# Expert outputs written over the expert's own weights, and scatters that begin with the eighth expert

### What does this kernel compute?

```python
h = rmsnorm(layernorm(x))
scores = softmax(h @ gate_w.T);  topk_w, topk_ids = top_k(scores, 4)
buf[expert, pos] = h[tok]                      # (32, 256, 256), sorted by expert
g, u = split(einsum('ech,ehf->ecf', buf, w13)) # 256 -> 2 x 128
eo = einsum('eci,eih->ech', silu(g) * u, w2)   # 128 -> 256
routed[tok] += eo[expert, pos] * flat_w        # sum of a token's 4 outputs
out = x + residual + routed + shared
```

### What was edited?

VectorE copies an expert's output over that expert's own gate and up weights, so there are 32 buffers in place of eight, and the copies wait for no earlier scatter. The gathered rows, the sums and the partial sums move to the arrays of the down weights, of the context, of the input and of the normalised rows. The last rows of all experts are stored by one DMA after the last expert, not by eight. A scatter waits until its expert is copied and, in addition, until eight experts are.

```diff
+HELD = 8
...
-        w13_flat = w13_all[:, :, :, :, :].rearrange("p e h a f -> p (e h a f)")
...
-        yo_home = (v_all, x_all)
-        yo = [home[:, 2 * q:2 * q + 2, :] for home in yo_home for q in range(YB // 2)]
-        G = w13_flat[:, 0:B * K * C].rearrange("p (b k c) -> p b k c", b=B, k=K)
...
+        yo = [w13_all[:, e].rearrange("p h a f -> p (h a f)").rearrange("p (a c) -> p a c", a=2) for e in range(E)]
+        G = w2_all[:, :, :].rearrange("p (b k) c -> p b k c", b=B)
+        res = v_all
+        part = x_all[:, 0:2 * (K - 1), :].rearrange("p (n k) c -> p n k c", n=2)
+        pool_part = n_row[:, :, :].rearrange("p b c -> p (b c)")[:, 0:(K - 1) * C].rearrange("p (k c) -> p k c", k=K - 1)
...
-                if e % 4 == 0 and e:
-                    store_last(e // 4 - 1)
-            store_last(E // 4 - 1)
+            sp.wait_ge(s["f_yo"], E)
+            sp.dma_start(last_rows.rearrange("(o e) c -> o e c", o=1),
+                         w13_all[P - 1:P, :, 1].rearrange("p e a f -> p e (a f)")).then_inc(last_stored, 16)
...
             def scatter_out(e, q):
-                pool.wait_ge(s["f_yo"], e + 1)
+                pool.wait_ge(s["f_yo"], max(e + 1, HELD))
                 for a in range(2):
                     pool.indirect_dma_start(rows_out, bass.IndirectOffsetOnAxis(ap=pick_idx[:, e, a:a + 1], axis=0),
-                                            yo[q][:, a, :], None, bounds_check=PICKS - 1, oob_is_err=False)\
+                                            yo[e][:, a, :], None, bounds_check=PICKS - 1, oob_is_err=False)\
                         .then_inc(row_out[q], 16)
...
-            def rows_out_to_sbuf(e, q, n):
+            def rows_out_to_sbuf(e):
                 dve.wait_ge(s["f_y"], e + 1)
-                if n:
-                    dve.wait_ge(row_out[q], 32 * n)
-                    if q % 4 == 0:
-                        dve.wait_ge(last_stored[q // 4], 16 * n)
-                dve.tensor_copy(yo[q], FY[q % 2]).then_inc(s["f_yo"], 1)
+                dve.tensor_copy(yo[e], FY[e % 2]).then_inc(s["f_yo"], 1)
```

More of the change, by code:

```diff
@@ L180, in xattn_moe @@
         gathered = [sem(f"gathered{b}") for b in range(B + 1)]
-        last_stored = [sem(f"last_stored{m}") for m in range(2)]
+        last_stored = sem("last_stored")
         zeroed = [sem(f"zeroed{a}") for a in range(2)]
@@ L239, in load_rows @@
                     .then_inc(xg_in[e % XB], 16)
[L241 to L245, removed]
             for b in range(B):
@@ L279, in _ @@
             sp.wait_ge(out_done, 16 * len(mine))
-            for m in range(2):
-                sp.wait_ge(last_stored[m], 16 * E // YB)
+            sp.wait_ge(last_stored, 16)
         @block.gpsimd
@@ L357, in _ @@
             with pool.If(flag != 0):
-                for m in range(2):
-                    pool.wait_ge(last_stored[m], 16 * E // YB)
+                pool.wait_ge(last_stored, 16)
                 for m in range(B * K):
@@ L750, in _ @@
                 if e:
-                    rows_out_to_sbuf(e - 1, (e - 1) % YB, (e - 1) // YB)
+                    rows_out_to_sbuf(e - 1)
                 if e + AHEAD < E:
                     picks_of_slots(e + AHEAD)
-            rows_out_to_sbuf(E - 1, YB - 1, E // YB - 1)
+            rows_out_to_sbuf(E - 1)
             dve.wait_ge(s["sh_b"], B // 2)
```

### Where does the old version spend its time?

The page is one execution under the profiler, slowest core; times in us unless marked ns, Lnnn a source line. Parts: engine busy times, 40 slices in busy tenths (PEclk is TensorE's granted clock), DMA queues, the critical chain, the costliest instruction groups (busy, mean ns, idle before and its releaser), DMA issues.

```text
span 203.5 us, 2768 instructions
## 1 busy us (share of the span) xinstructions
PE 126.4 (62%) x707; PEld 109.2 (54%) x707; DVE 122.1 (60%) x386; ACT 86.6 (43%) x254; POOL 115.9 (57%) x145
## 2 busy tenths in 40 slices
PE   1223587788676397389999999999999810000000
PEld 0112466687665375268998899999899700000000
DVE  2578899999963434204776558768576710016980
ACT  4234777766656500124564347556465300004500
POOL 7130116888877771001777777777777777705830
PEclk9999999555755558759999999999999985555555
DMA  5999999999999999662464747474731111169820
GB/s 147 351 351 340 340 338 341 373 372 378 368 380 372 373 376 326 200 236 74 141 191 119 206 132 200 119 237 117 224 107 47 54 54 52 51 226 374 336 82 26
DMA packets 39886, 46.45 MB, mean 228 GB/s; under 512 B 4201, under 2 KB 36661, under 8 KB 39868
## 3 DMA queue, kind: packets, MB, share of 16 engines
q1 hardware_dynamic: 34816, 37.30, 56.9%
q0 software_dynamic: 4608, 8.54, 12.0%
q10 hardware_dynamic: 444, 0.40, 0.6%
HBM read 27.95 MB, written 22.45 MB: 248 GB/s over the span
## 4 chain that ended last, share of the span: by engine, by line
PE 29%; POOL 24%; issue 18%; DVE 13%; DMA 11%; ACT 1%; SPq 1%; POOLq 0%
PE bank L882 14%; POOL rows_in L332 12%; POOL rows_out L345 10%; PE bank L896 6%; DVE w_all L770 6%; PE bank L873 5%; DMA w_all<-rows_out 3%; DMA x_all<-in_x_dram 3%; DMA rows_in<-n_row,slot_all 3%; POOL rs L322 2%; DVE S L565 2%; DMA xg<-rows_in 1%; DMA rows_out<-x_all,pick_idx 1%; DVE st L524 1%; PE bank L840 1%
## 5 line engine op out<-in xcount | busy, mean ns | idle before, releaser
L882 PE MATMUL bank<-xT,w_all 128*128 128x128 f32 (+1 forms) x256 | 47.5, 329 | 0.5 <-ACT xT L486 0.5
L345 POOL DMA_INDIRECT rows_out<-v_all,pick_idx x32 | 31.4, 980 | 21.6 <-DVE v_all L744 12.8
L486 ACT ACTIVATE xT<-bank,cols 128x256 f32<-128x256 f32 x64 | 26.9, 471 | 35.6 <-PE bank L873 35.5
L882 PEld LDWEIGHTS bank<-xT,w_all 128*128 128x128 f32 x256 | 38.7, 195 | 3.7 <-issue 1.1
L332 POOL DMA_INDIRECT rows_in<-n_row,slot_all x32 | 32.3, 1010 | 9.1 <-issue 8.8
L345 POOL DMA_INDIRECT rows_out<-x_all,pick_idx x32 | 31.1, 973 | 9.8 <-issue 9.2
L736 DVE TENSOR_TENSOR act_t<-sg,bank 128x256 f32<-128x256 f32 x32 | 13.5, 421 | 25.6 <-ACT sg L491 25.6
L896 PE MATMUL bank<-w_all,act_t 128*128 128x256 f32 x92 | 25.2, 381 | 0.6 <-DVE act_t L736 0.6
L873 PE MATMUL bank<-ident,xg 128*128 128x128 f32 x128 | 20.1, 284 | 4.8 <-DMA xg<-rows_in 4.8
L873 PEld LDWEIGHTS bank<-ident,xg 128*128 128x128 f32 x128 | 16.7, 147 | 8.5 <-DMA xg<-rows_in 5.2
L491 ACT ACTIVATE sg<-bank 128x256 f32<-128x256 f32 x32 | 12.3, 384 | 16.9 <-PE bank L882 16.0
(11 more groups left out here) (112 smaller groups left out, 206.7 us busy)
## 6 DMA issues: line engine op xcount, KB each, us to landing
w_all<-in_L_ffn_w_dram SPq DMA_DIRECT2D x12, 1024.0 KB, 14.9
rows_in<-xT SPq DMA_DIRECT2D x32, 264.0 KB, 5.9
xg<-rows_in SPq DMA_DIRECT2D x32, 264.0 KB, 3.5
w_all<-rows_out SPq DMA_DIRECT2D x7, 512.0 KB, 7.2
x_all<-in_x_dram SPq DMA_DIRECT2D x1, 768.0 KB, 6.2
v_all<-in_ctx_dram SPq DMA_DIRECT2D x1, 768.0 KB, 7.8
out_dram<-w_all SPq DMA_DIRECT2D x5, 128.0 KB, 1.7
rows_in<-n_row,slot_all POOLq DMA_INDIRECT x32, 5.8
```

What stands on the lines that cost most here:

```text
L345: pool.indirect_dma_start(rows_out, bass.IndirectOffsetOnAxis(ap=pick_idx[:, e, a:a + 1], axis=0), yo[q][:, a, :], None, bounds_check=PICK ...
L486: last = act.activation(xT[:, j, h, :], FX[j][:, h, :], ACT.Copy, scale=nw[:, h:h + 1])
L882: last = nc.tensor.matmul(FG[j][:, a, 0:slots], w13_all[:, e, h, a, :], xT[:, j, h, 0:slots], start=(h == 0), stop=(h == HC - 1))
```

### How fast was the old version?

| | before |
|---|---|
| median of 3 runs (lowest to highest) | 205.55 us (204.31 to 205.84) |
| the profiled execution: its own time, its span | 205.48 us, 203.5 us |
| TensorE busy | 126.4 us (62%) |
| VectorE busy | 122.1 us (60%) |
| GpSimd busy | 115.9 us (57%) |
| ScalarE busy | 86.6 us (43%) |
| chain that ended last, scatters of outputs (L345) | 10% of the span |
| chain that ended last, issue | 18% of the span |

### What happened to the run time?

Change in run time: +8.0%.

The changed kernel takes 221.49 us, the median of 10 runs (219.75 to 222.83), against 205.33 us before (10 runs, 204.29 to 207.68): a ratio of 1.080, with a 95% interval of 1.076 to 1.084. That is 16.2 us more. The profiled execution took 220.75 us, its span is 218.9 us. The hold, in all that follows, is the added condition that no scatter of outputs starts before eight experts are copied.

What follows compares the result with a forecast made beforehand. The prediction took GpSimd's 64 scatters, one every 1.28 us, to bound the kernel where the change acts. Starting them at the eighth copy added 15.9 us to 205.55 us, giving 221.4 us, between 219.5 and 223.0 us.

Steps and rivals of the forecast that it cites:

- What bounds the kernel there: In the experts' stretch, GpSimd's 64 scatters set the pace: every 1.28 us, 0.97 us work and 0.30 us gap.
- The price of the hold: Before the first scatter: it needs the eighth copy, at 110.31 us, instead of the first, at 94.16 us.
- Nothing absorbs it: From first to last scatter: nearly back to back, so the last starts near 192.6 us, 16.0 us later.
- The freed buffers: At VectorE's copies: removing their waits on earlier scatters gains nothing, since the copies wait for TensorE alone.
- The other side: Between scatters: the 0.30 us gap vanishes with eight outputs in stock, 19 us back, about 202 us; faster by over 1%: 0.03.
- The first scatter: At the start of GpSimd's scatters: 1.51 us after the eighth copy's start, at 111.82 us.
- The stretch behind the last scatter: At the kernel's end: the tail of gathers and sums keeps its length, only moving to other buffers.
- the prediction's rows: Over the whole kernel: last scatter near 192.6 us, 16.0 us later; the sum was 205.55 + 15.9 = 221.4 us.

### Why was the prediction right?

The main cause of the 16.2 us is the hold: GpSimd's scatters of the experts' outputs begin with the eighth expert instead of the first, and their train, which already stood back to back and ended last, is pushed back as a whole. With the hold alone put into the kernel before, it took 221.42 us; with the change complete but for the hold, 205.4 us, where the kernel before took 204.85 us on the same chip.

- **What bounds the kernel there.** The prediction said that GpSimd's issue of 64 scatters does, at a beat of 1.28 us that no other engine sets. The runs bore that out: with half of the scatters left out and no hold, GpSimd waited for VectorE between them and the kernel took 195.87 us, although the scatters left out had moved only 0.41 MB. In the changed kernel the beat is the same while VectorE and TensorE work as in the 25 us in which they don't, with the DMA engines 16% busy. In these 25 us it is also the same for a scatter that moves 102 GB/s as for one that moves almost nothing. The Trainium skill, on the page "DMA: Bandwidth & Descriptors" (section "SWDGE vs HWDGE vs iDMA"), says that the descriptors of a DMA issued from GpSimd are computed by a program on GpSimd's own cores; the trace agrees as far as it goes, with 0.97 us of GpSimd time for each scatter and the DMA engines 84% idle beside it in these 25 us. What the 0.97 us consist of no run here shows.
- **The price of the hold.** It was put at the time from the first copy to the eighth, 16.15 us, with 1.51 us from a copy to its scatter. In the changed kernel the first scatter starts 17.66 us behind the first copy, which is that sum to the hundredth. Doubling the hold gave 240.93 us, 19.4 us more, for 19.5 us between the eighth and the sixteenth copy.
- **Nothing absorbs it.** The prediction said that the train can't, since it had almost no holes. From the first scatter to the last were 80.93 us before and 80.71 us after; the 0.2 us are one early gap, 0.51 us before and 0.30 us after. The opposite case was run, too: with half of the scatters GpSimd has 1.28 us of work for an expert that takes TensorE 1.8 us or more, and with the hold the last scatter again starts 70.93 us behind the first copy, as without it (197.05 against 195.87 us).
- **The freed buffers are worth nothing here.** The prediction read that from the copies, which waited for TensorE alone. The change without the hold is at a ratio of 1.002 to the kernel before (0.999 to 1.005). With the hold and only eight buffers the copies do wait, 19.8 us in all, and the end still doesn't move (221.42 against 221.49 us), as the copies then lie ahead of a train that is longer than they are.
- **The other side.** The strongest way to a faster kernel was that the gap of 0.30 us between scatters goes away with a stock of outputs, for 202 us. It stayed 0.30 us with eight in stock and with sixteen.
- **Terms that were off, one against the other.** The first scatter was put at 111.82 us and started at 110.57 us in the profiled execution, because the work ahead of the first copy ended 1.25 us earlier; other kernels with the same hold had 112.19 and 112.24 us, so this looks like the spread of executions and no work of the change. The stretch behind the last scatter, which was to keep its length, has 27.6 us where it had 26.9 us; all three profiles with the new places and all scatters (the changed kernel, and it without the hold and with the hold doubled) have 27.5 to 27.8 us, so this may be the new places' own cost, which the times don't resolve. And the prediction's rows add up to an end 16.1 us later, where its sum took 15.9 us. That the forecast of 221.4 us meets the 221.49 us to 0.1 us is luck; that it lies close by is not.

How the rows are read matters here. A row of a scatter ends after 0.97 us, while the chain has 2.28 us from its start to its landing. The Trainium skill, on the page "Perfetto Trace Analysis" (section "DMA Instruction — SWDGE (GPSIMD)"), says that the profiler's end of such a DMA is the moment when the last descriptor is written, not when the data have moved; the two numbers agree with that, and so do the bytes: while the last expert's first scatter is worked on, from 190.00 us, the DMA engines move 0 GB/s, and in the beat behind it 102 GB/s. So the rows give the beat of the train, and the landing stands once, behind the last one.

### What carries over to other kernels?

When an engine issues a train of equal steps back to back and the end hangs on the last one, a microsecond of later start is a microsecond of later end, and neither more buffers nor a stock of finished work buys it back. Before a start is put off, set two times against each other: the late start plus the number of steps times the beat (here 110.6 + 63 x 1.28 = 191.2 us), and the time at which the last input is there (here its copy starts at 162.4 us, and its step could start 1.5 us later); only where the second is the later one, as with half of the scatters, is the delay free. And free buffers help a producer that waits for them: look in the list of waits whether it does.

### What did the runs show of the hardware?

The beat of back-to-back indirect scatters of up to 128 rows of 1 KB was steadier than expected: 1.28 us, 0.97 us of work and 0.30 us of gap, wherever the output had been ready for a while, with VectorE copying beside it or idle, and with the DMA engines at a share of 0.48 or of 0.16. Where the output had only just become ready, four of the seven kernels show a gap of 0.44 to 0.51 us once. The beat does not depend on the rows that move either: scatters behind which the DMA engines moved 102 GB/s and 1 GB/s stand at the same 1.28 us. So half of this kernel's train goes to scatters, those of each expert's second 128 rows, that carry 0.41 MB of the 4.2 MB of outputs (4,096 rows of 1 KB).
